# Shared expert of a decoder layer on seven tiles of 128 tokens instead of eight of 112, with its rows passed through memory

### Which function is being tuned?

```python
x = x + attn(layernorm(x), W_K, W_Q, W_V, W_O)
x = x + xattn(layernorm(x), ctx, Wq, Wk, Wv)
h = layernorm(x)
w, sel = top_k(softmax(h @ gate_w.T), 2); w = w / w.sum()
out = silu(h @ shared_gate.T) * (h @ shared_up.T) @ shared_down.T
y = silu(h @ expert_gate[e].T) * (h @ expert_up[e].T) @ expert_down[e].T
x = x + out + sum_e combine[:, e] * y[e]
```

### What does the change do?

The shared expert takes tokens 0 to 511 in its first half and 512 to 895 in its second: four and three tiles of 128. The residual rows, which lie by batches of 112, are stored to the output in memory as each batch's cross-attention ends, and loaded back as tiles of 128 into `xt`, which lies on top of `xs`; the loads wait for the last normalised rows and for all stores. The shared expert adds to `xt`, and `xt` is stored. Buffers for the first half are sized for 512 tokens, those for the second for 384. Context blocks 0 and 1, and no longer 2 and 3, are fetched ahead.

```diff
+TL = 128
+SH = (4 * TL, NT - 4 * TL)
...
+        xt = over("xt", [128, NA, D], F32, place_xs)
...
-            return high_rows if t % 2 else low_rows, slice(t // 2 * T, t // 2 * T + T)
+            return high_rows if t % 2 else low_rows, slice(t // 2 * TL, t // 2 * TL + TL)
...
-                w.wait_ge(*xT_done[3][4 * n + 3])
+                w.wait_ge(*xT_done[3][NB - 1 if n else 4])
...
-                    i = mm3(GU[u][:, 0:HT], at(p, ALL, toks(z, 128)), at(xT, ALL, k, toks(n * HT, HT)), k == 0, k == KC - 1)
+                    i = mm3(GU[u][:, 0:SH[n]], at(p, ALL, toks(z, 128)), at(xT, ALL, k, toks(n * SH[0], SH[n])), k == 0, k == KC - 1)
...
-                    i = mm3(AC[b][0:T, :], at(hs[c % 2], part, toks(b * T, T)), at(p, part, toks(z, D)), c == 0, c == NS - 1)
+                    i = mm3(AC[b][:, :], at(hs[c % 2], part, toks(b * TL, TL)), at(p, part, toks(z, D)), c == 0, c == NS - 1)
...
-                for t in range(4):
+                for t in range(3):
...
-                    job_down(*prev, (2, 3))
+                    job_down(*prev, (2,))
...
-                    e.tensor_tensor(xs[:, 4 + t, :], xs[:, 4 + t, :], YB[u][0:T, :], ALU.add).then_inc(*y_done.did(u))
+                    w.wait_ge(*rows_in[4 + t]["tile"])
+                    e.tensor_tensor(xt[:, 4 + t, :], xt[:, 4 + t, :], YB[u][:, :], ALU.add).then_inc(*y_done.did(u))
...
-            for b in range(4):
-                w.wait_ge(*ac_full[0, NS - 1, b])
-                w.wait_ge(*rows_n[NB - 1])
-                e.tensor_tensor(xs[:, b, :], xs[:, b, :], AC[b][0:T, :], ALU.add).then_inc(*xs_first.did(b))
+            for t in range(4):
+                w.wait_ge(*ac_full[0, NS - 1, t])
+                w.wait_ge(*rows_in[t]["tile"])
+                e.tensor_tensor(xt[:, t, :], xt[:, t, :], AC[t][:, :], ALU.add).then_inc(*xs_first.did(t))
...
+                    ctx_load(0)
+                    ctx_load(1)
+                    wkv_load(2)
+                    v_move(NH // 2 - 1, 1)
                     ctx_load(2)
                     ctx_load(3)
-                    wkv_load(2)
-                    v_move(NH // 2 - 1, 1)
-                    ctx_load(0)
-                    ctx_load(1)
...
+            def rows_store(b):
+                w.wait_ge(*row_done[2 * b + 1])
+                e.dma_start(out_d[b * T:(b + 1) * T, :], xs[:, b, :]).then_inc(*stored.did(("rows", b)))
+
+            def tile_load(t):
+
+                w.wait_ge(*rows_n[NB - 1])
+                w.wait_ge(*stored["rows", NB - 1])
+                e.dma_start(xt[:, t, :], out_d[t * TL:(t + 1) * TL, :]).then_inc(*rows_in[t].did("tile"))
+
+            for b in range(NB):
+                rows_store(b)
...
             part_load(0, 0)
             part_load(0, 3)
+            for t in range(4):
+                tile_load(t)
             part_load(1, 0)
             part_load(1, 3)
+            for t in range(4, NA):
+                tile_load(t)
             part_load(2, 0)
```

More of the change, by code:

```diff
@@ L185, in decoder_layer @@
         ctx = [pair(f"ctx{i}", [128, KC, MS]) for i in range(2)]
-        start_p = place[0]
+        start_p = max(place[0], end_a + 4 * SH[0] * 4)
         wide = top - 32768
@@ L218, in decoder_layer @@
         assert room["mid"][0] == place_v
-        ctx_f23 = []
+        ctx_f01 = []
         for i in (2, 3):
             ctx.append(pairl(f"ctx{i}", [128, KC, MS], "mid"))
-            ctx_f23.append(over(f"ctx_f{i}", [128, KC, MS], F32, room["mid"][0] - (4 * KC * MS + 31 & ~31)))
+            ctx_f01.append(over(f"ctx_f{i}", [128, KC, MS], F32, room["mid"][0] - (4 * KC * MS + 31 & ~31)))
         assert room["mid"][0] <= place_v + NB * 256 * 4
+        ctx = ctx[2:] + ctx[:2]
         ee = [sbl(f"ee{i}", [MS, 4 * T], F32, "mid" if i < 6 else "z") for i in range(8)]
@@ L249, in decoder_layer @@
         for x_ in (sg, hh):
[L250 to L253, removed]
+            x_.append(over(f"sg{o}", [128, SH[0]], F32, o))
+            o += SH[0] * 4
+        hs.append([over(f"hs0{n}", [128, SH[0]], F32R, o + i * SH[0] * 4) for i, n in enumerate(("hi", "lo"))])
+        assert o + 2 * SH[0] * 4 <= start_p
         hT = [[over(f"hT0{n}", [128, 3, BS], F32R, o + i * 3 * BS * 4) for i, n in enumerate(("hi", "lo"))]]
@@ L256, in decoder_layer @@
         S2 = [over("S2hi", [128, SC], F32R, place_f), over("S2lo", [128, SC], F32R, o)]
-        sg.append(over("sg_s", [128, HT], F32, place_f + SC * 4))
+        sg.append(over("sg_s", [128, SH[0]], F32, place_f + SC * 4))
         o += SC * 4
[L259 to L262, removed]
+        hh.append(over("hh_s", [128, SH[0]], F32, o))
+        hs.append([over(f"hs_s{n}", [128, SH[0]], F32R, o + (i + 1) * SH[0] * 4) for i, n in enumerate(("hi", "lo"))])
+        end_s = o + 3 * SH[0] * 4
+        assert SC * 4 + SH[0] * 4 <= place_w - place_f and end_s <= place_w + 2 * KC * D * 4 + 2 * XH * 64 * 4
         ring = [S0, S1, S2]
@@ L275, in decoder_layer @@
         assert EW[1] <= place_f and end_s <= EW[0]
-        sg1, hh1 = sb("sg1", [128, HT], F32), sb("hh1", [128, HT], F32)
+        sg1, hh1 = sb("sg1", [128, SH[1]], F32), sb("hh1", [128, SH[1]], F32)
         hT.append([over(f"hT1{n}", [128, 3, BS], F32R, place[0] + i * 3 * BS * 4) for i, n in enumerate(("hi", "lo"))])
-        hs1 = pair("hs1", [128, HT])
-        assert 3 * BS <= HT and SC <= WU and SC == 3 * D
+        hs1 = pair("hs1", [128, SH[1]])
+        assert max(3 * BS, NI) <= SH[1] and SC <= WU and SC == 3 * D
         place_r = place[0]
@@ L400, in decoder_layer @@
             if prev:
-                y_uses += [prev[0:2]] if prev[0] == "e" else [prev[0:2] + (t,) for t in range(4)]
+                y_uses += [prev[0:2]] if prev[0] == "e" else [prev[0:2] + (t,) for t in range(3)]
         t_uses += [("h", its[-1][1])]
@@ L446, in decoder_layer @@
         wkv_in, wqx_in, gw_in, clear = lane("wkv", range(KC - 1)), lane("wqx", [0]), lane("gw", [0]), lane("clear", range(3))
[L447 to L451, removed]
+        ctx_lane = [lane(f"ctx{i}", [n for n in range(i, NB * MC, 2) if n > 1]) for i in range(2)]
+        ahead_in = lane("ahead", ("wkv", 0, 1))
+        ctx_in = [ahead_in if n < 2 else ctx_lane[n % 2] for n in range(NB * MC)]
+        ctx_from = [(ctx_f if n > 1 else ctx_f01)[n % 2] for n in range(NB * MC)]
         row_parts = {}
@@ L461, in decoder_layer @@
         v_moved = [lane(f"v{k}", [(p, i) for p in range(NH // 2) for i in range(len(moves[k]))]) for k in range(2)]
-        rows_in = [lane(f"rows{b}", range(len(row_parts[b]))) for b in range(NB)]
+        rows_in = [lane(f"rows{b}", [*range(len(row_parts[b])), "tile"]) for b in range(NB)]
         sf_in = [lane(f"sf{i}", range(i, NS, 2)) for i in range(2)]
@@ L470, in decoder_layer @@
         added = [lane(f"added{i}", range(i, NBLK, 4)) for i in range(4)]
-        stored = lane("out", range(NB))
+        stored = lane("out", [("rows", b) for b in range(NB)] + [*range(NA)])
         padded = lane("pad", [0])
@@ L501, in decoder_layer @@
         gw_hi, gw_lo = sig("gw_hi", [0]), sig("gw_lo", [0])
-        ctx_hi, ctx_lo = [sig(k, [2, 3, 0, 1, *range(4, NB * MC)]) for k in ("ctx_hi", "ctx_lo")]
+        ctx_hi, ctx_lo = sig("ctx_hi", range(NB * MC)), sig("ctx_lo", range(NB * MC))
         kb_full, summed, rooted = (sig(n, items) for n in ("kb_full", "summed", "rooted"))
@@ L519, in last_block, with by_tile, side_by_side @@
         def last_block(t):
-            return high_rows if t % 2 else low_rows, slice(t // 2 * T, t // 2 * T + T)
[L523 to L527, removed]
+            return high_rows if t % 2 else low_rows, slice(t // 2 * TL, t // 2 * TL + TL)
+        def by_tile(bank, tiles, a):
+            return bank.rearrange("p (i a t) -> p i a t", a=2, t=TL)[:, 0:tiles, a, :]
+        def side_by_side(x, tiles):
+            return x[:, 0:tiles * TL].rearrange("p (i t) -> p i t", t=TL)
         s_hi, s_lo = sig("s_hi", third), sig("s_lo", third)
@@ L940, in down_pe @@
                                 part, z = last_block(d)
-                                i = e.matmul(AC[d][0:T, :], hs[1][x][part, z], p[y][part, toks(D, D)], start=False, stop=y == 1)
+                                i = e.matmul(AC[d][:, :], hs[1][x][part, z], p[y][part, toks(D, D)], start=False, stop=y == 1)
                                 if y:
@@ L1018, in job_down @@
                         w.wait_ge(*h_lo[1, 2 * j])
-                        mm3(YB[u][0:T, :], at(hs[0], ALL, toks(t * T, T)), at(p, ALL, toks(1024, D)), True, False)
+                        mm3(YB[u][:, :], at(hs[0], ALL, toks(t * TL, TL)), at(p, ALL, toks(1024, D)), True, False)
                     w.wait_ge(*h_lo[1, NS - 1])
@@ L1023, in job_down @@
                             u, (part, z) = (kind, j, t), last_block(t)
-                            i = e.matmul(YB[u][0:T, :], hs1[x][part, z], p[y][part, toks(WU + D, D)], start=False, stop=y == 1)
```

(78 more changed lines are left out.)

### What does the profiler show before the change?

One profiled execution on the slowest core, in us unless ns is written; L12 is line 12 of the kernel. 1 busy time (PEld: TensorE's weight loads), 2 busy tenths in 40 slices (PEclk: granted clock), 3 DMA queues, 4 the chain that ended last, 5 costly groups with the idle time before them and its releaser, 6 DMA issues.

```text
span 908.0 us, 17948 instructions
## 1 busy us (share of the span) xinstructions
PE 894.3 (98%) x7106; PEld 780.6 (86%) x7106; DVE 594.8 (66%) x1307; ACT 466.6 (51%) x1119; POOL 207.0 (23%) x147
## 2 busy tenths in 40 slices
PE   9999999999999999999999999999999999999995
PEld 8998989898989898777877777777788888999994
DVE  7887575757575635765654655656458868888883
ACT  5533434343434344547666756666574336656651
POOL 0143233333333235101101101001000810224223
PEclk9999999999999999999999999999999999999998
DMA  6221232323212115141101001000032785999973
GB/s 223 65 93 41 94 123 94 122 95 121 98 49 100 35 47 181 34 129 44 51 1 36 24 13 36 13 24 13 12 119 76 260 274 202 362 288 300 294 211 46
DMA packets 40178, 100.88 MB, mean 111 GB/s; under 512 B 7984, under 2 KB 18336, under 8 KB 38176
## 3 DMA queue, kind: packets, MB, share of 16 engines
q1 hardware_dynamic: 35792, 90.56, 29.5%
q0 software_dynamic: 4304, 9.19, 5.0%
HBM read 73.74 MB, written 16.81 MB: 100 GB/s over the span
## 4 chain that ended last, share of the span: by engine, by line
PE 89%; DVE 4%; POOL 2%; DMA 1%; ACT 1%; issue 1%; SPq 0%; DVEq 0%
PE bank L587 23%; PE bank L588 22%; PE bank L589 22%; PE bank L844 5%; PE bank L861 5%; PE bank L687 3%; PE bank L663 2%; PE bank L703 1%; PE bank L675 1%; DMA ctx_f<-ctx 1%; PE bank L804 1%; PE bank L970 1%; PE bank L871 1%; POOL wkv_lo L2311 1%; PE bank L978 1%
## 5 line engine op out<-in xcount | busy, mean ns | idle before, releaser
L1369 ACT ACTIVATE ee<-bank 125x448 f32<-125x448 f32 x192 | 91.2, 549 | 28.3 <-PE bank L844 28.3
L1617 DVE TENSOR_TENSOR E_lo<-F,E_hi 128x940 fp32r<-128x940 f32 (+3 forms) x62 | 80.8, 1321 | 3.1 <-ACT E_hi L1136 3.1
L587 PE MATMUL bank<-wkv_hi,ctx_hi 128*125 128x512 f32 x192 | 80.0, 417 | 0.8 <-POOL ctx_lo L2311 0.8
L2311 POOL TENSOR_TENSOR ctx_lo<-ctx_f,ctx_hi 128x500 fp32r<-128x500 f32 x24 | 30.5, 1274 | 208.4 <-ACT ctx_hi L1136 208.4
L588 PE MATMUL bank<-wkv_hi,ctx_lo 128*125 128x512 f32 x192 | 76.2, 397 | 0.0
L589 PE MATMUL bank<-wkv_lo,ctx_hi 128*125 128x512 f32 x192 | 75.7, 394 | 0.0
L1136 ACT ACTIVATE E_hi<-F 128x940 fp32r<-128x940 f32 (+3 forms) x62 | 67.7, 1139 | 8.8 <-PE bank L589 4.9
L2421 POOL DMA_INDIRECT out<-yg,meta x21 | 40.9, 1948 | 130.6 <-DMA out<-yg,meta 75.1
L2311 POOL TENSOR_TENSOR wqk_lo<-wqk_f,wqk_hi 128x1024 fp32r<-128x1024 f32 x14 | 35.1, 2507 | 155.3 <-ACT wqk_hi L1136 155.3
L1903 DVE COPY kT<-bank 128x250 f32<-128x250 f32 x48 | 20.1, 418 | 69.2 <-PE bank L804 68.8
L587 PE MATMUL bank<-wv_hi,xT_hi 128*128 128x256 f32 x224 | 63.4, 283 | 0.1
(11 more groups left out here) (411 smaller groups left out, 2578.7 us busy)
## 6 DMA issues: line engine op xcount, KB each, us to landing
F<-wexp SPq DMA_DIRECT2D x14, 1408.0 KB, 7.5
F<-wexp SPq DMA_DIRECT2D x14, 768.0 KB, 7.5
wqk_f<-wqk SPq DMA_DIRECT2D x16, 512.0 KB, 4.3
ctx_f<-ctx SPq DMA_DIRECT2D x24, 250.0 KB, 2.6
slots<-zt SPq DMA_DIRECT2D x3, 1799.0 KB, 8.3
xg<-slots SPq DMA_DIRECT2D x21, 256.0 KB, 6.8
wv_f<-wv SPq DMA_DIRECT2D x8, 512.0 KB, 5.2
wo_f<-wo SPq DMA_DIRECT2D x8, 512.0 KB, 3.4
```

The costliest lines, as they stand in the source:

```text
L587: e.matmul(out, a[0], b[0], start=first, stop=False)
L1369: e.activation(ee[(4 * n + r) % 8][:, :], SX[r][0:MS, 0:4 * T], ACT.Exp, scale=0.25).then_inc(*x_exped.did((n, r)))
L1617: return e.tensor_tensor(out, src, high.bitcast(F32), ALU.subtract)
L2311: return e.tensor_tensor(out, src, high.bitcast(F32), ALU.subtract)
```

### What were the times without the change?

| What | Value |
|---|---|
| Time, median of three | 909.82 us |
| Profiled execution's own time | 909.81 us |
| Span of the profile | 908.0 us |
| TensorE busy | 894.3 us (98%), 7106 matmuls |
| TensorE weight loads busy | 780.6 us (86%) |
| VectorE busy | 594.8 us (66%) |
| ScalarE busy | 466.6 us (51%) |
| GpSimd busy | 207.0 us (23%) |
| Granted clock of TensorE, mean | 0.996 |

### What was predicted before the run?

TensorE, busy for 894.3 of 908.0 us, was taken to bound the kernel; savings of 3.5 (down matmuls) + 0.2 (half block) + 0.8 (context wait) = 4.5 us gave 905.3 us, range 903.8 to 908.3 us.

### Did it help?

Run time stayed within half a per cent, down by 0.27%.

The changed kernel took 907.18 us (median of 22 runs, 906.7 to 911.8) against 910.06 us for the kernel before in the same series (22 runs, 908.71 to 912.4). The ratio of the times is 0.9973, 95% interval 0.9967 to 0.9979: faster by 0.27%, about 2.5 us (1.9 to 3.0 us by the interval; the two medians lie 2.9 us apart). The profiled executions' spans are 905.3 us after and 908.0 us before, 2.7 us apart.

A forecast was written before the change was run, and what follows sets the result against it.

The forecast's parts named there:

- Fifteen full matmuls, 3.5 us: Shared expert's down projection, five full blocks: seven tiles need 105 matmuls instead of 120; 15 at 0.23 us save 3.5 us.
- The up projections cancel between the halves: Shared expert's up projections: 132 matmuls grow by 0.023 us each, 3.0 us in all, and 132 shrink by as much.
- The half block gives 0.2 us: Down projection's half block of 64 rows, two tiles sharing the array: the odd tile out leaves about 0.2 us gain.
- The context order gives the whole wait of 0.8 us: Loading context blocks 0 and 1 ahead removes TensorE's 0.8 us wait for the first block's low part.
- The passage through memory stays hidden: Row stores run while queues are nearly idle; tile loads take about 5 us, with some 5 us spare before VectorE's additions.
- the rival of the forecast: Late tile loads delay VectorE's additions and next split 6 us or more; about 912 us; slower by over 0.2%: chance 0.05.
- The longer first half gives VectorE about 1.5 us more before TensorE needs the next split: At the second half's split weights, where TensorE waited only 0.3 us, VectorE was to gain about 1.5 us more.

### Why was the prediction right in direction and range, and where a step of it failed?

The main cause of the measured 2.5 us (0.27%) is fewer matmuls on TensorE, which is busy for 98% of the span before and after. A down projection moves 512 columns for each token tile, full or not, and with seven tiles instead of eight 15 full matmuls went, at 0.233 us from one start to the next: 3.5 us. The loading order of the first context blocks gave another 0.6 us. Of these 4.1 us, 1.4 us came back as waits of TensorE for split weights, the low parts that VectorE makes: 0.3 us in all before, 1.7 us after, 1.5 us of it in one wait, ahead of the third block of the second half's up projections (block two). That leaves the 2.7 us by which the profiled spans differ, and 4.5 us had been forecast. The forecast left the new wait out; its range held because the wait is smaller than the 3.0 us of room above the forecast.

Point by point:

- *Fifteen full matmuls, 3.5 us.* Right. From the matmul behind the new wait to the end of the half block, 60 such matmuls took 14.1 us before and 45 took 10.7 us after, 3.4 us less. The whole stretch is 5.4 us shorter: 84 shorter up projections give an estimated 2.4 us more, and 0.3 us is lost where TensorE waits, briefly, for a split a second time.
- *The up projections cancel between the halves.* Right in the sum. 512 columns cost 0.233 us from start to start, 448 cost 0.205 and 384 cost 0.177. These are means over 31 and twice 45 successive starts, so a matmul grew by 0.028 us where 0.023 had been put down. The first half got 3.3 us longer, where 3.0 was forecast; the second half's 132 up matmuls gave an estimated 3.8 us back. The page "TensorE: Matmul & The Clock Gate" of the Trainium skill, section "Back-to-back issue gap", gives the isolated gap of a warm engine as the columns divided by 2.4 GHz plus about 2.5 ns. That makes an estimated 215.8, 189.2 and 162.5 ns; these traces show 14 to 17 ns more for each, nearly the same at all three widths, and the measurement decides. The same section has about 131 ns for 512 columns in a stream of weight loads and matmuls; in this stream, with a weight load for every matmul, the trace shows 233 ns.
- *The half block gives 0.2 us.* It gave none. In the half block of 64 rows two token tiles share the array. Three matmuls of the second half's lone third tile take 0.89 us, and so did six of a pair, so losing one of the two saves nothing. The section "Part 3: Packing small matmuls — row/col tiling" of the same page of the Trainium skill has matmuls on different row groups overlap, with about 4 ns for each further one, and the two 0.89 us agree with it.
- *The context order gives the whole wait of 0.8 us.* The mechanism was right and the size a little off: with the loading order alone changed, the wait went and cross-attention began 0.59 us earlier; the profiled span was 0.7 us shorter, and the time 909.21 against 909.72 us.
- *The passage through memory stays hidden.* Right. With all row stores and tile loads left out, the 1.5 us wait and the lines around it stood where they were and the time was 907.22 us, against 907.18 us with them. So the rival of the forecast, tile loads so late that VectorE's additions slip by 6 us or more, did not come about: a tile load took a median of 6.0 us to land where about 5 had been put down, and VectorE found the tiles there. One detail of the change is told wrong ahead of the forecast: the stores do not go out as each batch's cross-attention ends. They stand behind other loads in the queue's order, and all eight were issued from 673.3 to 682.9 us, where the share of busy DMA time was 0.18 before and is 0.69 now. It cost nothing there.
- *The longer first half gives VectorE about 1.5 us more before TensorE needs the next split, so no wait was added to the sum.* This is the step that failed. It moved TensorE's need later and left VectorE where it was. But VectorE works through its list in order, and that list hangs on TensorE's passes: the product over the half block waits for a gate and up pass that now ends 2.7 us later, and behind it come a weight split of 1.7 us, the expert numbers, another split, four additions of 2.5 us, and only then the split that TensorE wants. VectorE reached the additions at 719.2 us instead of 716.5 us, 2.7 us late. TensorE, whose first passes of the second half had become 1.4 us shorter, wanted the split only 1.3 us later than before and waited 1.5 us, where it had waited 0.3 us.

Two kernels show that it is this order, and the one without the passage has shown that it is not memory. With the four additions moved behind the split, the wait fell from 1.5 to 0.3 us and the profiled span from 905.3 to 904.3 us. With TensorE's pass over the half block issued 12 matmuls earlier, the wait fell to 0.8 us. The traces divide the 2.7 us of lateness roughly. ScalarE, which must be done with a weight split before it turns to that pass, was done with it 1.8 us later than before (710.6 against 708.8 us), and then waited 0.8 us for the pass; with the pass earlier that wait was gone and TensorE's was 0.7 us shorter. The 1.8 us come down the list from VectorE's routing work, whose last result came at 702.9 us instead of 701.3 us. Part of that lateness is in waits for TensorE's longer passes (VectorE's product over block three waits 0.86 us for one and did not wait before); how it splits beyond that stays open.

### What carries over to other kernels?

Where the moving side of a matmul is the weights, its cost did not depend on how full the token tile was (0.23 us from start to start with 112 tokens and with 128), so fill the tiles first; but a half-height tile that lost its partner in the array saved nothing (0.89 us with it and without). When work moves from the second part of a stage to the first, follow the dependent engines too: their lists hang on the engine that got slower, so they move later with it, and the engine that feeds them may then reach their results before they are ready (here 1.5 us before). Before a long list of additions on the helper engine, ask which of them anybody needs soon, and put the weight split that the bottleneck engine wants ahead of the rest.

### What did the runs show of the hardware that was not expected?

The passage through memory loads the queues where they are already busy. From 714 to 730 us the mean rate was 321 GB/s before and 401 GB/s after, and the 768 KB weight loads took a median of 7.4 us to land before and 11.1 us after. With the row stores and tile loads left out of the changed kernel, it was 303 GB/s and 8.7 us, so about 100 GB/s and 2.4 us of the landing time are the passage's, and the rest of the longer landing is not. The time of the kernel did not move with it (907.22 us without the passage, 907.18 us with it), since the block that TensorE waited for landed 7.9 us after its issue at 710.6 us, some 4 us before ScalarE came to it at 722.6 us.
